# Gathering each aligned run of 512 edges once in the neighbour sum of a four-layer graph network

## The edit

Items are no longer cut from each block's first edge. The edges are cut once into 202 runs of 512 that start at multiples of 512 (NW), the last one partly filled, and an item is a pair of a block and a run that holds edges of it. A run that holds edges of two blocks gives two items. The list still has 228 entries for all three edge stages. The first stage computes, for each item, its run (as a count of runs that must have landed, and as the slot of a ring of eight in which it lies) and, for each run, the number of items that have to be done before it can be dropped.

The neighbour sum gathers by run and not by item: four indirect DMAs for each of 202 runs, into a ring of eight slots (SR). The source indices come straight from the input `src` by four DMAs of SyncE, in pieces of 16 bytes (four edges to a partition and run), the first eight runs apart from the others. SyncE counts the runs that have landed in order, and releases slots to GpSimd with a lag of two runs. TensorE reads two values an item into registers, one item ahead, waits for the count of runs and addresses the slot by register. Semaphore `a_ps` is now one count in place of six.

```diff
 BI = 4
 NBT = NI // BI
+NW = -(-E // EW)
+SR = 8
 QS = 4
...
-                dve.tensor_tensor(cb[:, :], off[:, 1:2], off[:, 0:1], ALU.subtract)
-                dve.drain()
-                dve.tensor_scalar(stepj[:, :], stepj[:, :], cb[:, 0:1], 0.0, ALU.is_lt, ALU.add, accum_out=nit[:, 0:1])
-                dve.drain()
-                dve.tensor_scalar(nit[:, :], nit[:, :], 1.0, None, ALU.max)
+                dve.tensor_scalar(off[:, 1:2], off[:, 1:2], -1.0, off[:, 0:1], ALU.add, ALU.max)
+                dve.drain()
+                dve.tensor_copy(wini[:, :], off[:, :])
+                dve.drain()
+                dve.tensor_scalar(wini[:, :], wini[:, :], 9, None, ALU.logical_shift_right)
+                dve.drain()
+                dve.tensor_copy(winf[:, :], wini[:, :])
+                dve.drain()
+                dve.tensor_scalar(nit[:, :], winf[:, 1:2], 1.0, winf[:, 0:1], ALU.add, ALU.subtract)
...
-                dve.tensor_scalar(val[:, 0, :], itn[:, :], istart[:, 0:1], float(EW), ALU.subtract, ALU.mult)
+                dve.tensor_scalar(val[:, 0, :], itn[:, :], istart[:, 0:1], winf[:, 0:1], ALU.subtract, ALU.add)
+                dve.tensor_scalar(val[:, 1, 0:NW], itn[:, 0:NW], winf[:, 0:1], 1.0, ALU.subtract, ALU.add)
                 dve.tensor_scalar(val[:, 2, :], itn[:, :], istart[:, 0:1], bcol[:, 1:2], ALU.is_gt, ALU.add)
                 dve.drain()
                 dve.tensor_tensor(sel[:, 0, :], sel[:, 0, :], sel[:, 1, :], ALU.mult)
-                dve.tensor_scalar(val[:, 0, :], val[:, 0, :], off[:, 0:1], float(E), ALU.add, ALU.min)
+                dve.tensor_scalar(val[:, 0, :], val[:, 0, :], float(NW), None, ALU.min)
+                dve.tensor_scalar(val[:, 1, 0:NW], val[:, 1, 0:NW], 0.0, nit[:, 0:1], ALU.max, ALU.min)
+                dve.drain()
+                dve.scalar_tensor_tensor(out=val[:, 0, :], in0=val[:, 2, :], scalar=256.0, in1=val[:, 0, :], op0=ALU.mult, op1=ALU.add)
                 dve.drain()
                 dve.tensor_tensor(val[:, 0, :], val[:, 0, :], sel[:, 0, :], ALU.mult)
-                dve.tensor_tensor(val[:, 1, :], val[:, 2, :], sel[:, 0, :], ALU.mult)
                 dve.drain().then_inc(val_built, 1)
...
-                dve.tensor_copy(K["items"][0:1, 0, :], pVal[0])
-                dve.tensor_copy(both[:, 0, :], pVal[1])
-                dve.drain()
+                dve.tensor_copy(both[:, 3, :], pVal[0])
+                dve.tensor_copy(upto[:, :], pVal[1][:, 0:NW])
+                dve.drain()
+                dve.tensor_scalar(both[:, 0, :], both[:, 3, :], 8, None, ALU.logical_shift_right)
+                dve.tensor_scalar(both[:, 4, :], both[:, 3, :], 255, None, ALU.bitwise_and)
+                dve.drain()
+                dve.tensor_copy(row[:, 0, :], both[:, 4, :])
+                dve.drain()
+                dve.tensor_scalar(K["items"][0:1, 0, :], row[:, 0, :], float(EW), float(E), ALU.mult, ALU.min)
+                dve.tensor_scalar(K["items"][0:1, 3, :], row[:, 0, :], float(NW - 1), 1.0, ALU.min, ALU.add)
+                dve.tensor_scalar(both[:, 3, :], row[:, 0, :], float(NW - 1), None, ALU.min)
+                dve.drain()
+                dve.tensor_scalar(K["items"][0:1, 4, :], both[:, 3, :], SR - 1, None, ALU.bitwise_and)
...
+            dve.wait_ge(recs_in, 16 * (NI + 1))
+            dve.tensor_copy(K["items"][0:1, 0, 0:NW], upto[:, :])
...
     with Stage(nc, name) as S:
         W = D + 1
         zero = S.sb("zero", [P, D])
-        idx = S.sb("idx", [P, NI, G], I32)
         dl = S.sb("dl", [P, NI, G])
-        row = S.sb("row", [P, SL, G, W])
+        row = S.sb("row", [P, SR, G, W])
         oh = S.sb("oh", [P, SL, G, P])
         acc = S.sb("acc", [P, SL, W])
+        srcw = S.sb("srcw", [P, NW, G], I32)
         all_agg = M["agg"]
         pA = [S.ps(f"pA{j}", [P, 512]) for j in range(2)]
         many = lambda k: S.sems_of(k, SL)
-        row_ready, oh_ready, a_ps, item_done, filed = (many(k) for k in ("row_ready", "oh_ready", "a_ps", "item_done", "filed"))
-        consts, idx_ready, dl_done, next_in, cleared = (S.sem(k) for k in ("consts", "idx_ready", "dl_done", "next_in", "cleared"))
+        oh_ready, item_done, filed = (many(k) for k in ("oh_ready", "item_done", "filed"))
+        row_ready = S.sems_of("row_ready", SR)
+        a_ps, landed, freed = S.sem("a_ps"), S.sem("landed"), S.sem("freed")
+        consts, dl_done, next_in, cleared, src_zero, src_first, src_in = (
+            S.sem(k) for k in ("consts", "dl_done", "next_in", "cleared", "src_zero", "src_first", "src_in"))
         block = S.block()
 
         def turn(i):
...
 
         @block.gpsimd
         def _(pool):
+            pool.memset(srcw[:, NW - 1, :], 0)
+            pool.drain().then_inc(src_zero, 1)
             pool.memset(row[:, :, :, D:W], 1.0)
             pool.memset(acc[:, SL - 1, :], 0.0)
             pool.memset(zero[:, :], 0.0)
             pool.drain().then_inc(consts, 1)
-            pool.wait_ge(idx_ready, 1)
-            for i in range(NI):
-                s, n = turn(i)
-                if n:
-                    pool.wait_ge(a_ps[s], n)
+            for w in range(NW):
+                if w == 0:
+                    pool.wait_ge(src_first, 16)
+                if w == SR:
+                    pool.wait_ge(src_in, 48)
+                if w >= SR:
+                    pool.wait_ge(freed, w - SR + 1)
                 for g in range(G):
-                    pool.indirect_dma_start(row[:, s, g, 0:D], None, table[:, :],
-                                            bass.IndirectOffsetOnAxis(ap=idx[:, i, g:g + 1], axis=0)).then_inc(row_ready[s], 16)
+                    pool.indirect_dma_start(row[:, w % SR, g, 0:D], None, table[:, :],
+                                            bass.IndirectOffsetOnAxis(ap=srcw[:, w, g:g + 1], axis=0)).then_inc(row_ready[w % SR], 16)
 
         @block.vector
         def _(dve):
-            dve.tensor_copy(idx[:, :, :], K["recs"][:, :, :, 1]).then_inc(idx_ready, 1)
             dve.tensor_tensor(dl[:, :, :], K["recs"][:, :, :, 2].bitcast(F32), K["itf"][:, :, 0:1].to_broadcast([P, NI, G]), ALU.subtract).then_inc(dl_done, 1)
             dve.wait_ge(dl_done, 1)
             dve.wait_ge(consts, 1)
...
             def onehots(i):
                 s, n = turn(i)
                 if n:
-                    dve.wait_ge(a_ps[s], n)
+                    dve.wait_ge(a_ps, i - SL + 1)
                 dve.tensor_tensor(oh[:, s, :, :], K["iota"][:, :].unsqueeze(1).to_broadcast([P, G, P]),
                                   dl[:, i, :].unsqueeze(2).to_broadcast([P, G, P]), ALU.is_equal).then_inc(oh_ready[s], 1)
 
...
                 before = (s - 1) % SL
                 if i:
                     dve.wait_ge(item_done[before], (i - 1) // SL + 1)
-                dve.wait_ge(a_ps[s], n + 1)
+                dve.wait_ge(a_ps, i + 1)
                 if n:
                     dve.wait_ge(filed[s], n)
                 dve.scalar_tensor_tensor(out=acc[:, s, :], in0=acc[:, before, :], scalar=K["itf"][:, i, 1:2], in1=pA[s % 2][:, 0:W],
...
         @block.tensor
         def _(pe):
             pe.wait_ge(consts, 1)
+            def window(i):
+                return (pe.value_load(K["items"][0:1, 3, i:i + 1], min_val=1, max_val=NW),
+                        pe.value_load(K["items"][0:1, 4, i:i + 1], min_val=0, max_val=SR - 1))
+
+            ahead = window(0)
             for i in range(NI):
                 s, n = turn(i)
+                upto, held = ahead
+                if i + 1 < NI:
+                    ahead = window(i + 1)
                 pe.wait_ge(oh_ready[s], n + 1)
-                pe.wait_ge(row_ready[s], 16 * G * (n + 1))
+                pe.wait_ge(landed, upto)
                 if i >= 2:
                     pe.wait_ge(item_done[(i - 2) % SL], (i - 2) // SL + 1)
                 for g in range(G):
-                    last = pe.matmul(pA[s % 2][:, 0:W], oh[:, s, g, :], row[:, s, g, :], start=(g == 0), stop=(g == G - 1))
-                last.then_inc(a_ps[s], 1)
+                    last = pe.matmul(pA[s % 2][:, 0:W], oh[:, s, g, :], row[:, bass.ds(held, 1), g, :].rearrange("p o c -> p (o c)"), start=(g == 0), stop=(g == G - 1))
+                last.then_inc(a_ps, 1)
 
         @block.scalar
         def _(act):
...
 
         @block.sync
         def _(sp):
+            full, rest = divmod(E, EW)
+            quads, left = divmod(rest, G)
+            sp.dma_start(srcw[:, 0:SR, :], A["src"][0:SR * EW].rearrange("(w p g) -> p w g", p=P, g=G)).then_inc(src_first, 16)
+            sp.dma_start(srcw[:, SR:full, :], A["src"][SR * EW:full * EW].rearrange("(w p g) -> p w g", p=P, g=G)).then_inc(src_in, 16)
+            sp.wait_ge(src_zero, 1)
+            sp.dma_start(srcw[0:quads, full, :], A["src"][full * EW:full * EW + quads * G].rearrange("(p g) -> p g", g=G)).then_inc(src_in, 16)
```

(22 more changed lines are left out.)

## The program it belongs to

```python
src = jnp.concatenate([_s, _d, _loop]); dst = jnp.concatenate([_d, _s, _loop])
_o = jnp.argsort(dst, stable=True)
src, dst = src[_o], dst[_o]                      # 103125 edges
...
deg_out = jnp.clip(jax.ops.segment_sum(ones, src, num_segments=n), 1.0)
deg_in = jnp.clip(jax.ops.segment_sum(ones, dst, num_segments=n), 1.0)
h = feats * jax.lax.rsqrt(deg_out)[:, None]
m = jax.ops.segment_sum(h[src], dst, num_segments=n) * jax.lax.rsqrt(deg_in)[:, None]
```

## Where the time went without the edit

| what | value |
|---|---|
| median of three runs | 6733.41 us |
| the profiled execution's own time | 6684.46 us |
| its span | 6682.8 us |
| mean granted TensorE clock, of full speed | 0.781 |
| busy in the span: TensorE | 4332.2 us (65%) |
| VectorE | 3454.5 us (52%) |
| GpSimd | 3176.4 us (48%) |
| ScalarE | 2182.9 us (33%) |
| gathers of the neighbour sum, first and last start | 2505.9 and 3792.6 us |
| matmuls of the neighbour sum, first and last start | 2516.7 and 3811.0 us |

### Profiler output for the unedited kernel

How to read it: one execution, slowest core, us unless ns; L and a number is a source line. 1 busy time by engine, 2 the same in 40 slices (tenths; PEclk the granted TensorE clock), 3 DMA queues, 4 the chain that set the end, 5 groups by cost and what they waited for, 6 DMA issues and landing times. The chain is left out here.

```text
span 6682.8 us, 90484 instructions
## 1 busy us (share of the span) xinstructions
PE 4332.2 (65%) x24913; PEld 3133.4 (47%) x24913; DVE 3454.5 (52%) x6689; ACT 2182.9 (33%) x7656; POOL 3176.4 (48%) x3187
## 2 busy tenths in 40 slices
PE   6996667777777734545444537887646666666666
PEld 4664445554444423333333436775335555555553
DVE  4453666666666661212211231112558888888885
ACT  1222455555555430000000111222224554445551
POOL 0422566666666137667766520002155565665551
PEclk8897777777777876767676778998878888888885
DMA  4334666666666525333333407872366666666673
GB/s 134 126 124 163 187 199 201 200 199 199 201 199 197 115 79 185 93 93 92 91 93 93 69 34 254 269 252 86 110 197 203 199 208 203 204 207 196 204 188 102
DMA packets 509934, 1077.05 MB, mean 161 GB/s; under 512 B 94770, under 2 KB 322388, under 8 KB 505993
## 3 DMA queue, kind: packets, MB, share of 16 engines
q0 software_dynamic: 204144, 617.42, 32.6%
q1 hardware_dynamic: 296854, 452.03, 20.2%
q10 hardware_dynamic: 8512, 2.74, 0.2%
HBM read 964.49 MB, written 194.54 MB: 173 GB/s over the span
## 5 line engine op out<-in xcount | busy, mean ns | idle before, releaser
L777 POOL DMA_INDIRECT l3e_kv<-t_table,k_recs x912 | 969.6, 1063 | 677.8 <-ACT l3e_vw L1054 376.5
L777 POOL DMA_INDIRECT l0e_kv<-t_table,k_recs x912 | 969.1, 1063 | 636.7 <-ACT l0e_vw L1054 374.8
L1469 PE MATMUL l2e_pA<-l2e_row,l2e_oh 128*128 128x257 f32 x1824 | 623.6, 509 | 780.2 <-issue 315.1
L1423 POOL DMA_INDIRECT l2e_row<-t_table,l2e_idx x912 | 900.7, 988 | 388.0 <-issue 268.0
L1469 PEld LDWEIGHTS l2e_pA<-l2e_row,l2e_oh 128*128 128x128 f32 x1824 | 454.0, 258 | 949.5 <-issue 862.0
L1011 PE MATMUL l0e_pA<-l0e_vw,l0e_ohf 128*128 128x260 f32 x1824 | 650.8, 492 | 199.0 <-issue 138.8
L963 PE MATMUL l3e_pQE<-l3e_qb,l3e_ohT 128*128 128x256 bf16 x2736 | 424.6, 316 | 412.1 <-issue 386.1
L1054 ACT ACTIVATE l0e_vw<-l0e_kv,l0e_w 128x64 f32<-128x64 f32 x2736 | 679.9, 334 | 0.0
L1054 ACT ACTIVATE l3e_vw<-l3e_kv,l3e_w 128x64 f32<-128x64 f32 x2736 | 679.7, 334 | 0.0
L1448 DVE SCALAR_TENSOR_TENSOR l2e_acc<-l2e_acc,k_itf,l2e_pA 128x257 f32<-128x257 f32 x228 | 109.9, 482 | 1059.8 <-issue 978.3
L1011 PEld LDWEIGHTS l0e_pA<-l0e_vw,l0e_ohf 128*128 128x128 f32 x1824 | 412.7, 239 | 366.6 <-issue 219.8
(11 more groups left out here) (469 smaller groups left out, 7118.9 us busy)
## 6 DMA issues: line engine op xcount, KB each, us to landing
exp_w<-in_L_gnn_w SPq DMA_DIRECT2D x224, 512.0 KB
t_table<-l0n_tab SPq DMA_DIRECT2D x26, 2048.0 KB, 6.9
l0e_qb<-t_q SPq DMA_DIRECT2D x228, 192.0 KB
l3e_qb<-t_q SPq DMA_DIRECT2D x228, 192.0 KB
t_agg<-l0e_acc SPq DMA_DIRECT2D x228, 130.0 KB
t_agg<-l3e_acc SPq DMA_DIRECT2D x228, 130.0 KB
l0e_drow<-t_drow SPq DMA_DIRECT2D x57, 512.0 KB
l3e_drow<-t_drow SPq DMA_DIRECT2D x57, 512.0 KB
```

The source lines that it names most:

```text
L777: pool.indirect_dma_start(kv[:, n % SK, g, :], None, table[:, :], bass.IndirectOffsetOnAxis(ap=K["recs"][:, n, g, ridx:ridx + 1], axis=0)) ...
L1423: pool.indirect_dma_start(row[:, s, g, 0:D], None, table[:, :], bass.IndirectOffsetOnAxis(ap=idx[:, i, g:g + 1], axis=0)).then_inc(row_rea ...
L1469: last = pe.matmul(pA[s % 2][:, 0:W], oh[:, s, g, :], row[:, s, g, :], start=(g == 0), stop=(g == G - 1))
```

## Forecast, written ahead of the run

GpSimd's gathers were taken to bound the neighbour sum, not TensorE. Fewer gathers (147 us) plus ring (30 us) minus index loads (12 us) gave 165 us saved, so 6568 us, 8 times in 10 between 6500 and 6635.

## Timing with the edit

Run time went down by 1.7%.

The changed kernel takes 6614.86 us (median of 4 runs, 6610.86 to 6615.73) against 6730.88 us for the kernel before in the same comparison: a ratio of 0.9828, with a 95% interval of 0.9811 to 0.9845, so 116 us faster. The profiled execution has a span of 6609.2 us.

A forecast was written before the change was run, and what follows sets the result against it.

The forecast's parts named there:

- the likeliest case: Whole kernel: 6568 us, from 165 us saved in the neighbour sum; chance 0.93 for faster.
- one of its terms: Neighbour sum, GpSimd's waits for a slot: the eight-deep ring was to save 30 us.
- 104 gathers at a pitch of 1.41 us: Neighbour sum, GpSimd: removing 104 of 912 gathers, all on the path setting the stage's end, saves 147 us.
- the ring of eight: Neighbour sum, slot refills: no longer waiting for TensorE's work on the run six back saves 30 of 106 us.
- a smaller start-up charge: Neighbour sum, index loads: the forecast charged 12 us, with the first load ahead of the first gather.
- rows land late and in bunches: Neighbour sum, full ring: VectorE stands idle up to 19.9 us, TensorE up to 17.0 us, and GpSimd lacks slots.
- 165 us forecast for the path of the gathers: Neighbour sum: 147 us from fewer gathers plus 30 us from the ring minus 12 us for index loads.
- 12 us for index loads: Neighbour sum: about 25,700 pieces of 16 bytes, the first load ahead of the first gather, cost 12 us.
- about 6485 us with every wait for a slot gone: Whole kernel: the forecast time if every ring wait in the neighbour sum goes.
- The rival: Neighbour sum, TensorE: register loads and register-addressed matmuls add 2.6 us an item, stage grows 125 us to 6860 us; slower 0.04.

## Review

### Why the prediction was right, and where it was wrong

The main cause of the gain is the number of gathers. The neighbour sum is paced by GpSimd, which issued 912 gathers before and 808 after, and the stretch of the gathers fell from 1286.7 to 1162.2 us. With 104 gathers put back into a spare tile and all else as changed, the kernel took 1.0004 times the time before (0.9992 to 1.0016), so all the rest of the change together came to between 5 us gained and 11 us lost.

- Forecast 6568 us, between 6500 and 6635; measured 6614.86. The direction and the range held, and the likeliest case was 47 us too fast. The range held although one of its terms had the wrong sign, because that term was small beside the gathers'.
- Forecast that 104 gathers at a pitch of 1.41 us give 147 us. That pitch held 14 us of waits for slots, so 133 us were for the gathers themselves; GpSimd's busy time and issue gaps fell by 107.1 + 36.1 = 143.2 us. This step held.
- Forecast that the ring of eight would remove 30 of the 106 us of waits for a slot that the 808 gathers would still have had. This step failed. The sum left 76 us of them; in all, the waits rose from 120.0 to 137.6 us, 62 us more than forecast. Of that, 10 us came back from the gathers themselves and 9 us from a smaller start-up charge, which leaves 42 us of the miss of 47 (165 us forecast for the path of the gathers, 122.8 us read from the traces). The premise was that "rows land late and in bunches". They do not: the last recorded landing of a run came 2.5 us (median) and at most 7.2 us after its fourth gather started, and SyncE waited 12.2 us in all for landings and 789.5 us for TensorE's count. What comes late is TensorE's done signal: 95 of 228 adds started over 5 us, and up to 25.5 us, behind the recorded end of their matmuls.
- More slots bought nothing within what was run. The waits for slots were 120.0 us with six slots (before), 137.6 with eight, and 121.0 with four, and the kernel with four stood at 0.9772 of before (0.9752 to 0.9792), where the changed kernel, measured apart from it, stood at 0.9828. With GpSimd never stopped for TensorE, only 52 of 228 items got through in the 1103 us of gathers, one per 16 gathers where the pattern was steady, and 176 in the 332 us behind them. With a memset and a drain behind each gather, 3.57 us from one gather to the next, or with the rows loaded by SyncE's plain DMAs at 250 GB/s, no signal was held. So the signals are held while GpSimd issues gathers back to back, and a stop of GpSimd, which the prediction counted as pure loss, also lets them out. That more slots only postpone the stops fits all of this and was not shown by itself, nor was why the stops add up to much the same 120 to 138 us in each kernel.
- Forecast 12 us for index loads; the first gather waited 2.8 us for them. SyncE was kept 16.23 us by the issue of one of them, which put the first matmul 19.4 us behind the first gather (10.8 before), without showing in the end. The term was too large.
- Forecast about 6485 us with every wait for a slot gone. By the prediction's own terms this bound is 6480 us without the 12 us for index loads and 6492 us with them; nothing hung on it.
- The rival, that register loads and addresses slow TensorE to 6.2 us an item, did not come about: with gathers left out after the first eight runs, items took 2.01 us with the register loads and addresses in place.

What in the chip ties TensorE's signal to gathers issued back to back by GpSimd, and whether it is the signal or the unrecorded rest of the matmul that waits, stays open. The profile's matmul ends are modelled and can't tell, though they were good to 0.4 us in both kernels without a hold.

### What to carry to other kernels

Where GpSimd's gathers pace a stage, count them: each one taken away was worth 1.1 to 1.4 us here. Before buying slots for waits, look which of the waits on the release path is long, the landing or the consumer's signal, and try the ring at half its depth too: here it cost nothing (0.9772 of before with four slots, 0.9828 with eight, measured apart). A consumer that looks idle after its recorded end may be one whose signal has not come out, and it is the line of the wait, not the releaser that the profile guesses, that tells.

### What the hardware showed that was not expected

- With gathers 1.25 us apart and no stop, TensorE's done signals came out at one per 16 gathers, 22.40 us, and some 40 us behind the recorded end of the matmuls, while in the timelines shown the other engines answered one another within about 0.2 us (the add at 3331.64 us, GpSimd's next gather by way of SyncE at 3331.85).
- The hold ended when GpSimd's gathers stopped or thinned out: 2.8 us after a stop in the changed kernel (a gather ends at 3328.81, the add starts at 3331.64), 3.9 us after the last of all gathers where only eight runs were gathered (2562.47 and 2566.36). At 3.57 us a gather there was no hold.
- TensorE without gathers beside it ran at a granted clock of 0.99 (the 2.4 GHz level nearly throughout) with 1.8 us an item beside plain loads and 2.0 us without any; between the held signals it idled and was granted 0.54 on average, mostly the 1.2 GHz level, and the same eight records, 2.00 us in the changed kernel's timeline, took 3.65 us.
